# Attention steps written out on three engines, and the first heads' loads spread over blocks

### Which function is being tuned?

```python
xn = layernorm(x)
q, k, v = split(xn @ w_qkv.T)            # 16 heads of 16
q, k = rope(q), rope(k)
attn = softmax(q @ k.T / 4)              # 2048 x 2048 for each of 4 x 16 heads
a = (attn @ v) @ w_out.T
g = silu(xn @ (w_gate / 127).T) * (xn @ (w_up / 127).T)
out = x + a + g @ (w_down / 127).T
```

### What does the change do?

The loop over four heads is replaced on TensorE, VectorE and ScalarE by all 1051 steps written out, so `i` is always 0 and every wait compares with a constant. On SyncE the loop over blocks 1 to 13 of the first phase is written out too. The 16 loads of q and k of heads 0 and 1 were issued in one go between blocks 13 and 14; they are now issued two at a time behind blocks 6 to 13.

```diff
@@ -302,8 +302,6 @@
     STAB_ITEMS = 2
     HEAD_ITEMS = 4 * TILES + STAB_ITEMS
     assert HEAD_ITEMS % RING == 0
-    PRO = INV_AT
-    BODIES = (N1 - PRO) // UNROLL
 
     def head_of(g, at):
 
@@ -329,15 +327,9 @@
 
         return STAB_ITEMS * (head_of(g, STAB_AT) is not None)
 
-    def run_steps(eng, step):
-
-        for c in range(PRO):
-            step(c, 0)
-        if BODIES:
-            with eng.Fori(0, BODIES) as i:
-                for c in range(PRO, PRO + UNROLL):
-                    step(c, i)
-        for c in range(PRO + UNROLL * BODIES, STEPS_B):
+    def run_steps(step):
+
+        for c in range(STEPS_B):
             step(c, 0)
 
 
@@ -390,27 +382,40 @@
 
                 sp.dma_start(x_res[:, :, :], x_blocks[k + 1]).then_inc(xres_loaded, 16)
 
-        def load_head(hl, i):
-            h = hl + SLOTS * i
-            s = hl % SLOTS
-            head = (h & (H - 1)) * DH
-            tok = sequence_of(h) * (TILES * P)
-            src = qk_dram[:, :, bass.ds(head, DH), bass.ds(tok, TILES * P)]
+        def head_pieces(h):
+
+            s = h % SLOTS
+            head = h % H * DH
+            tok = h // H * (TILES * P)
+            src = qk_dram[:, :, head:head + DH, tok:tok + TILES * P]
+            pieces = []
             for r in (0, HALF):
-                sp.dma_start(q_op[r:r + 2 * DH, s, :], src[0, 0:2]).then_inc(qk_loaded[s], 16)
-                sp.dma_start(k_op[r:r + DH, s, :], src[1, 0]).then_inc(qk_loaded[s], 16)
-                sp.dma_start(q_op[r + 2 * DH:r + 3 * DH, s, :], src[0, 0]).then_inc(qk_loaded[s], 16)
-                sp.dma_start(k_op[r + DH:r + 3 * DH, s, :], src[1, 0:2]).then_inc(qk_loaded[s], 16)
+                pieces += [(q_op[r:r + 2 * DH, s, :], src[0, 0:2]), (k_op[r:r + DH, s, :], src[1, 0]),
+                           (q_op[r + 2 * DH:r + 3 * DH, s, :], src[0, 0]), (k_op[r + DH:r + 3 * DH, s, :], src[1, 0:2])]
+            return pieces
+
+        def load_piece(h, n):
+
+            dst, src = head_pieces(h)[n]
+            sp.dma_start(dst, src).then_inc(qk_loaded[h % SLOTS], 16)
+
+        def load_head(h):
+
+            for n in range(QK_LOADS):
+                load_piece(h, n)
 
         sp.dma_start(x_res[:, :, :], x_blocks[0]).then_inc(xres_loaded, 16)
         load_x(1)
         block_a(0, 2)
-        with sp.Fori(1, NBLK - 2) as k:
+        for k in range(1, NBLK - 2):
             block_a(k, 2)
-        sp.wait_ge(b_const, 2)
-        sp.wait_ge(staged_out, 16 * N_STAGED * (TILES // BLK))
-        load_head(0, 0)
-        load_head(1, 0)
+            n = 2 * (k - (NBLK - 2 - QK_LOADS))
+            if n == 0:
+                sp.wait_ge(b_const, 2)
+                sp.wait_ge(staged_out, 16 * N_STAGED * (TILES // BLK))
+            if n >= 0:
+                for m in (n, n + 1):
+                    load_piece(m // QK_LOADS, m % QK_LOADS)
         block_a(NBLK - 2, 1)
         block_a(NBLK - 1, 0)
 
@@ -462,7 +467,7 @@
         for h in range(HEADS):
             load_stab(h, 0)
             if h + 2 < HEADS:
-                load_head(h + 2, 0)
+                load_head(h + 2)
             if h >= 1:
                 place_output(h - 1)
             if h == HEADS - 2:
@@ -705,7 +710,7 @@
             if c > N1:
                 project(c - N1 - 1)
 
-        run_steps(pe, step)
+        run_steps(step)
 
 
         for q in range(STEPS_B - N1 - 1, NBLK * BLK):
@@ -813,7 +818,7 @@
                                          scale=to_score).then_inc(s2_used, 1)
                     item += 1
 
-        run_steps(act, step)
+        run_steps(step)
 
 
     @block.gpsimd
@@ -1209,7 +1214,7 @@
             if c > N1 and (c - N1) % 2 == 0:
                 add_y((c - N1) // 2 - 1)
 
-        run_steps(dve, step)
+        run_steps(step)
 
 
         for half in range((STEPS_B - N1 - 1) // 2, 2 * NBLK):
```

### Where does the old version spend its time?

How to read it: one execution, slowest core, us unless ns; L and a number is a source line. 1 busy time by engine, 2 the same in 40 slices (tenths; PEclk the granted TensorE clock), 3 DMA queues, 4 the chain that set the end, 5 groups by cost and what they waited for, 6 DMA issues and landing times.

```text
span 3216.6 us, 65476 instructions
## 1 busy us (share of the span) xinstructions
PE 2991.6 (93%) x19736; PEld 918.8 (29%) x19736; DVE 2811.8 (87%) x3214; ACT 2413.4 (75%) x4609; POOL 430.2 (13%) x672
## 2 busy tenths in 40 slices
PE   5888888799999999999999999999999999999999
PEld 3555555122222222222222222222222222222225
DVE  6666666999999989999999999989999999999972
ACT  4344444488888888888888888888888888888883
POOL 3444454000000000000000000000000000000000
PEclk9999999799999999999999999999999999999999
DMA  2222223011111111111111111111111111111115
GB/s 93 79 85 78 85 78 99 16 30 30 28 30 28 30 27 30 27 30 27 30 28 30 27 30 29 30 27 30 28 29 28 30 28 30 28 30 28 30 61 164
DMA packets 124612, 137.04 MB, mean 43 GB/s; under 512 B 43264, under 2 KB 103296, under 8 KB 124288
## 3 DMA queue, kind: packets, MB, share of 16 engines
q1 hardware_dynamic: 124288, 132.79, 14.7%
HBM read 88.15 MB, written 34.08 MB: 38 GB/s over the span
## 4 chain that ended last, share of the span: by engine, by line
PE 77%; issue 7%; DVE 7%; POOL 3%; ACT 3%; DVEq 0%; DMA 0%; ACTq 0%; POOLq 0%; SPq 0%
PE psum L686 32%; PE psum L702 29%; PE psum L651 14%; DVE row_max L1206 2%; PE psum L634 2%; POOL parts L863 2%; ACT probs L812 1%; PE psum L584 1%; POOL hT L869 1%; ACT silu L756 1%; PE psum L561 1%; DVE y_blk L1127 1%; POOL qk_rot L857 1%; DVE xn L987 1%; DVE rot_s L1105 0%
## 5 line engine op out<-in xcount | busy, mean ns | idle before, releaser
L1206 DVE TENSOR_REDUCE row_max<-psum 128x1 f32<-128x1024 f32 x2048 | 2402.4, 1218 | 136.2 <-PE psum L651 112.8
L812 ACT ACTIVATE probs<-psum 128x512 f32<-128x512 f32 x4096 | 2130.7, 602 | 409.9 <-PE psum L702 407.1
L702 PE MATMUL psum<-q_op,k_op 51*128 51x512 f16 x4096 | 1247.5, 387 | 42.6 <-ACT probs L812 20.2
L686 PE MATMUL psum<-probs,v_op 128*32 128x512 f32 x8192 | 1104.6, 611 | 8.3
L651 PE MATMUL psum<-k_op,q_op 48*128 48x512 f16 x4096 | 1044.0, 392 | 68.3 <-issue 46.4
L702 PEld LDWEIGHTS psum<-q_op,k_op 51*128 51x128 f16 x4096 | 314.2, 94 | 1358.2 <-ACT probs L812 1236.2
L925 POOL TENSOR_TENSOR acc_sb<-acc_sb,inv_rows 128x512 f32<-128x512 f32 x64 | 81.6, 1274 | 1843.8 <-DMA inv_rows<-inv_dram 1843.8
L651 PEld LDWEIGHTS psum<-k_op,q_op 48*128 48x128 f16 x4096 | 217.2, 94 | 361.9 <-DVE row_max L1206 304.0
L686 PEld LDWEIGHTS psum<-probs,v_op 128*32 128x32 f32 x8192 | 163.2, 108 | 262.0 <-issue 244.7
L749 ACT ACTIVATE parts<-qk_rot 128x512 f16<-128x512 f32 x64 | 40.3, 630 | 249.1 <-POOL qk_rot L857 249.1
L561 PE MATMUL psum<-xnT,w 128*128 128x512 f16 x768 | 189.0, 395 | 6.8 <-DVE h L1118 6.8
(11 more groups left out here) (102 smaller groups left out, 1021.0 us busy)
## 6 DMA issues: line engine op xcount, KB each, us to landing
qk_dram<-staged SPq DMA_DIRECT2D x64, 256.0 KB, 3.0
q_op<-qk_dram SPq DMA_DIRECT2D x128, 128.0 KB
k_op<-qk_dram SPq DMA_DIRECT2D x128, 128.0 KB
x_ln<-in_x SPq DMA_DIRECT2D x16, 512.0 KB, 3.5
x_res<-in_x SPq DMA_DIRECT2D x16, 512.0 KB, 4.6
y_dram<-y_blk SPq DMA_DIRECT2D x16, 512.0 KB, 3.2
k_op<-qk_dram SPq DMA_DIRECT2D x128, 64.0 KB
q_op<-qk_dram SPq DMA_DIRECT2D x128, 64.0 KB
```

The lines of the kernel that those rows point to most:

```text
L686: mm = pe.matmul(bank(7)[32 * j:32 * j + 32, :], v_op[:, h % 2, t, :], probs[:, g3 % 2, j * BANK:(j + 1) * BANK], start=(t == 0), stop=(t ...
L702: pe.matmul(bank(b), k_op[r:e, h % SLOTS, t * P:(t + 1) * P], q_op[r:e, h % SLOTS, j * BANK:(j + 1) * BANK], start=True, stop=True).then_i ...
L812: nc.scalar.activation(probs[:, g2 % 2, j * BANK:(j + 1) * BANK], bank(b), ACT.Exp, scale=to_score).then_inc(s2_used, 1)
L1206: nc.vector.tensor_reduce(row_max[:, hl % 2, t, half:half + 1], psum[:, 2 * half * BANK:(2 * half + 2) * BANK], AX.X, ALU.max).then_inc(s1 ...
```

### How long did it take before?

| | before |
|---|---|
| time, median of 3 | 3217.73 us |
| the profiled execution: its own time / its span | 3218.38 us / 3216.6 us |
| mean granted TensorE clock | 0.976 |
| TensorE busy | 2991.6 us (93%) |
| VectorE busy | 2811.8 us (87%) |
| ScalarE busy | 2413.4 us (75%) |
| GpSimd busy | 430.2 us (13%) |
| DMA of instructions | 3.18 MB and 1.06 MB |

### What happened to the run time?

New time over old: 0.9787, so faster.

| | before | after |
|---|---|---|
| time, median | 3216.20 us (4 runs, 3212.69 to 3222.36) | 3148.23 us (4 runs, 3146.44 to 3149.90) |
| the profiled execution: its own time / its span | 3218.38 / 3216.6 us | 3146.44 / 3144.5 us |
| mean granted TensorE clock | 0.976 | 0.986 |
| instructions executed | 65476 | 53247 |
| DMA of instructions, the two queues | 3.18 and 1.06 MB | 2.26 and 0.67 MB |

The ratio is 0.9787, with a 95% interval of 0.9775 to 0.9799. The forecast was 3147 us in a range of 3135 to 3165 us. The kernel before was measured again beside the experiments: its median there is 3217.24 us, and 3215.18 us beside the last two.

What follows compares the result with a forecast made beforehand. The prediction took TensorE to bound the attention, so only its standstills at the 14 jumps back could be won: 14 x 5.04 = 70.6 us off 3217.7, with register waits and loads at nothing, gives 3147 us, range 3135 to 3165 us.

Steps and rivals of the forecast that it cites:

- Who bounds the stretch: Attention, 64 heads: TensorE sets the pace, busy 38.09 of 38.90 us; VectorE close at 37.75 us; only a standstill can be won.
- The sum, 14 jumps at 5.04 us, 70.6 us: Attention loop of 15 bodies: writing it out removes 14 jumps back, each costing its head 5.04 us, 70.6 us in all.
- What the 5 us consist of: Head with a jump: of 5.04 us extra, 3.3 us is TensorE's wait, the rest lower granted clock (0.96) and pipeline refilling.
- The engines refetch code after the jump: Attention loop's jumps back: TensorE's 14 waits without visible cause, 46.4 us in all, read as engines refetching code.
- Waits against a register for nothing: Attention steps: register waits becoming constant waits gain nothing, since a head costs the same as far as TensorE is busy.
- The loads and SyncE's loop at 0, give or take 3 us: First phase: moving head loads into earlier blocks and writing out SyncE's loop changes 0, give or take 3 us.
- Late fetches of long straight code: Written-out attention, strongest way to end slower: a 5.04 us stop in every head costs 252 us, ending at 3470 us.

### Why was the prediction right, and in what it was not?

**Main cause.** The kernel before ran its attention in a loop of four heads, with 14 jumps back. At each, TensorE, which sets the pace, stopped because the code at the jump's target was not at hand. With TensorE's loop alone put back into the changed kernel it took 3217.3 us, the time of the kernel before (ratio 1.0002, 0.9992 to 1.0012); with the loop only on VectorE it took 3148.1 us, the time of the changed kernel, 3148.2 us. With all steps written out and 14 jumps over a few instructions put in on each of the three engines it took 3148.9 us, so what costs is the jump to code no longer at hand, and not the jump itself.

**Who bounds the stretch: right.** The prediction took TensorE to set the pace (38.1 of 38.9 us of a head busy), so that only standstills could be won. A head still takes 38.9 us, now everywhere.

**The sum, 14 jumps at 5.04 us, 70.6 us: right in the sum.** From the first to the last start of the score matmul it is 2556.3 us before and 2485.7 after, 70.6 us; between the medians it is 68.0 us, 4.9 us per jump. That forecast and one pair of profiles agree to the digit is luck: runs of one kernel spread by 3 to 10 us. The size of 5.04 us had been taken from a single jump too, and the jumps are not alike: the first three heads with a jump in the kernel before took 43.95, 43.70 and 44.90 us against 38.9 us, so 4.8 to 6.0 us each. The one that was read happened to lie at the mean.

**What the 5 us consist of: right, and not the same at each jump.** The prediction split them into the visible wait of 3.3 us and the rest, for the clock and the refilled pipeline. After the first stop of the kernel before, of 3.56 us, a pair of matmuls took 0.61 us instead of 0.39 us, the lower of the two levels (1.2 for 2.4 GHz). With bodies of eight heads the first stop was 2.49 us, the matmuls kept 0.39 us, and that head lost only 997.92 - 956.58 - 38.90 = 2.4 us. But the next stop in that kernel, of 2.51 us, was followed by 0.61 us, so the length of the stop alone does not tell. The granted clock fell at 13 of the 14 jumps of the kernel before, at once or up to 1.2 us behind the stop: after one of 3.66 us the first pair still took 0.39 us. How much the clock takes shows in its mean over a head. The heads with the second and the third jump of the kernel before, in busy time by stretch (start and end, us, then PE, PEld, DVE, ACT, POOL busy, granted clock, DMA share, GB/s):

```profile
960.20:1003.90 43.70, 39.63 (x261) 9.46 (x261) 37.83 (x35) 33.85 (x67) 2.73 (x7) 0.96 0.11 28
1120.60:1165.50 44.90, 40.79 (x257) 9.64 (x257) 37.83 (x35) 33.86 (x67) 2.71 (x7) 0.92 0.12 27
```

The granted clock is 0.96 in the head that lost 4.8 us and 0.92 in the one that lost 6.0 us.

**"The engines refetch code after the jump": right for TensorE and ScalarE, wrong for VectorE.** This is the step that missed. The code traffic shows who refetches: with the loop on TensorE alone its instruction queue moved 194 packets instead of 138, and with the loop on ScalarE alone the other queue moved 145 instead of 83. But with the loop on VectorE alone that queue moved 68 instead of 83, and VectorE ran through the jump without an idle time. Its body is the smallest: between two jumps back VectorE executes 281 instructions, ScalarE 605 and TensorE 2465. With bodies of eight heads VectorE's is 561 instructions long, and there VectorE did stand still at each of the six jumps, for 1.1 to 1.2 us, and the queue moved 145 packets where it had moved 130 with bodies of four heads and more jumps. So VectorE's body of four heads stays at hand, and one of eight does not.

The Trainium skill, "Runtime: NRT & Kernel Launch", section "Instruction fetch mechanics", describes this: code is refilled in 16 KiB blocks ahead of execution, and a taken branch to code outside what is held forces a fetch before the engine goes on. The traces agree, with 2.5 to 3.7 us of TensorE's idle time at such a jump and packets of 16384 bytes in TensorE's instruction queue; those of the other queue hold 8192 bytes. By that page's 512 instructions held on most engines and 2048 on TensorE, an estimate puts VectorE's 281 inside, and its 561, ScalarE's 605 and TensorE's 2465 outside, which is how the runs came out; that the bounds lie just there no run here shows.

**The stops overlap.** TensorE's loop alone costs 69 us and ScalarE's alone 35 us, but both in the kernel before cost 69 us, not 104: their jumps lie at the same step, so they stop side by side. Writing out TensorE alone would then have left ScalarE's share behind. That kernel was not run; from the run with ScalarE's loop, as VectorE's costs nothing, an estimate is about 3183 us.

**Waits against a register for nothing: right.** With bodies of eight heads 896 steps instead of 960 still waited against registers, yet 41.9 of some 69 us came, in proportion to the jumps (8 of 14: 39.4 us) and not to the steps (5 us). A head without a jump takes 38.90 us with register waits and without, and VectorE's loop with all its register waits cost nothing.

**The loads and SyncE's loop at 0, give or take 3 us: right.** That part alone on the kernel before took 3217.0 us, ratio 1.0002 (0.9993 to 1.0012).

**Late fetches of long straight code: did not come.** The changed kernel shows no wait of TensorE in the long attention stretch whose cause is missing from the profile. Its code traffic fell from 4.24 to 2.93 MB: a loop too large to stay at hand is fetched in every pass anyway, and its body is longer by the register instructions, 393 of them on TensorE.

### What carries over to other kernels?

In a kernel near its bound, look for a wait for "issue" (idle time for which the profile shows no cause) on the pacing engine whose count is the number of bodies less one; multiply that count by what the stretch with it takes longer than its neighbours, not by the wait alone. A loop whose body is too long to stay at hand saves no code traffic, and it pays a stop at each jump: straight code takes the stops away, and a longer body makes them fewer. Engines that stop at the same point hide each other, so take the jumps off every engine with a long body; one with a short body (281 instructions here) can keep its loop, but a longer body can push it over the edge, as it did at 561.

### What did the runs show of the hardware?

- A jump back over 64 steps stopped TensorE for 2.5 to 3.7 us and cost the kernel 4.9 us at the mean; on ScalarE alone it cost 2.5 us, on VectorE nothing. Fourteen jumps over a few instructions on three engines left the time within its spread (0.7 us more).
- VectorE ran through the jump back where the body had 281 instructions and stood still 1.1 to 1.2 us where it had 561.
- Around a stop the granted clock mostly falls (at 13 of 14 jumps of the kernel before), at once or up to 1.2 us behind it. The length of the stop alone does not tell whether it does: it fell at one of 2.51 us and not at one of 2.49 us. With ScalarE's loop alone, where TensorE waited 1.2 to 1.6 us at the jumps, it fell at some jumps too (0.96 over the head with the second, 1.00 over the one with the first). So the price of a jump is uneven: 4.8 us in a head with a mean granted clock of 0.96, 6.0 us in one with 0.92.
- Register values for the waits added 393 executed instructions per body on TensorE, and no time: a head without a jump took 38.90 us either way.
